# Softmax probabilities of two row blocks in four turned by DMA transposes instead of TensorE, and multiplied by the values in fp16 parts

## The chip, the core and the metric

One core of a Trainium2 chip runs the whole kernel. The metric is the device time of one execution, in microseconds, and the time before is the median of three runs. All times of rows are from one profiled execution of the same kernel.

## What is computed

The input is x with 16 graphs of 512 nodes and 64 features, and one 512 x 512 weighted adjacency matrix. Four graph layers follow each other, each added to its input and normalised over the features. The change touches the second layer alone, the attention layer:

```python
def gat_layer(x, graph, W, b):
    h = x @ W
    s = jnp.einsum('bnd,bmd->bnm', h, h) * graph
    s = jnp.where(s == 0.0, NEG_INF, s)
    a = jax.nn.softmax(s, axis=2)
    return jnp.einsum('bnm,bmd->bnd', a, h) + b
heads = jax.vmap(lambda W, b: gat_layer(flow_x, graph, W, b))(Wh, bh)   # 8 heads of 128
x = leaky_relu(concatenation of the heads)
out = gat_layer(x, graph, W_out, b_out)                                 # one layer of 64
return leaky_relu(out)
```

## The kernel before, in words

**Units and steps.** The attention layer is cut into units of four steps. In the first phase ("heads") a unit is one graph with a pair of heads (e = 0, 1): 64 units. In the second phase ("out") it is a pair of graphs: 8 units. A step l is one block of 128 query rows (i = l % 4) of unit u = l // 4. It has two 512-wide rows of scores, one for each e. Four units are one graph of the first phase, and eight units (two graphs) are one turn of a hardware loop; the first turn and the second phase are written out.

**One step.** PE makes the scores of both e in a pair of PSUM banks: four bf16 matmuls of the mask (L963), then six fp16 matmuls (L973). DVE multiplies them by the adjacency, keeps them in one of eight slots of the buffer E and takes the row maximum (`scale_max`, L723). POOL negates the maximum (`negate`, L439). ACT takes the exponential and its sum (`exps`, L547). DVE inverts the sum (`recip`, L734). POOL multiplies both rows by it (`norm`, L445: two instructions of 512 elements). PE turns the 128 x 512 block of each e into 4 blocks of keys by 128 queries, as 16 fp32 transposes of 64 x 128 into two PSUM banks (`turn`, L988). ACT (`probs_low`, L555) and DVE (`probs_high`, L740) each copy one of those banks to the fp32 buffer PT.

**One unit.** PE multiplies the values by the turned probabilities: 8 fp32 matmuls of 512 columns, seen as 16 instructions, the two e side by side in the columns of the array (`times_values`, L1003). ACT and DVE split the result into two fp16 parts (L560, L745). PE multiplies by the head's weights (`head_out`, L1014), ACT and DVE add the bias and apply the leaky ReLU (L567, L752), and PE multiplies by W_out (`add_h2`, L1024). PE also makes the left side of the scores of a later unit (`left`, L932 to L934), which ACT and DVE split (L540, L715).

**Once for each graph** POOL makes two fp16 parts of x, each doubled (`double`, L425 and L427, the buffer XD), and a compact fp32 copy of the values (`values`, L433, XF). SP turns XD by two DMA transposes of 128 KB (`turn_columns`, L297), for which the first `left` of the graph waits.

**In the out phase** PE writes the values of a pair by rows (L1033, L1034), ACT copies them (`rows_sb`, L579, XV2), ACT takes the product back whole (L585), and after it DVE adds the bias (`take_out`, L764) and applies the leaky ReLU with two SBUF inputs (`leaky`, L773). POOL adds x (`add_x`, L451).

**What sets the order.** Each engine executes in order. `slot` (L207) writes out one slot for each step, and the number LAG of an operation says at how many slots behind its step it stands in its engine's program: 8.3 for `turn` puts the turn of step l into slot l + 8, and the fraction orders the operations of a slot. LAG sets the order on an engine and no time. Across engines only semaphores hold. So in slot s POOL executes `norm` of step s - 7 and `negate` of step s - 5, and PE executes `scores` of step s - 4 and `turn` of step s - 8.

The lines that the change touches: the arena's layout (L151 to L169), `probs` (L255), `turn_columns` (L290), `double` (L418), POOL's attention (L454), `probs_low` (L551), `rows_sb` (L576), `scale_max` (L717), `probs_high` (L736), `turn` (L977), `times_values` (L992).

Of the kernel before, what the change touches and what calls it, by code (L numbers as in the profile page):

```python
# [13 lines left out]
B = 16  # L14
# [3 lines left out]
H = 8  # L18
# [11 lines left out]
ARENA = 37568  # L30
# [10 lines left out]
    pm_rows xv2 no_ps g2 lr r1  # L41
# [12 lines left out]
    "cat_small": 14.5, "keep_high": 16.3, "rows_sb": 11.95,  # L54

    "left_low": 3.9, "recip": 6.9, "scale_max": 5.15, "probs_high": 8.85, "u_low": 13.35,
    "cat": 14.2, "keep_low": 17.0, "take_out": 14.8, "leaky": 16.2,

    "columns": 0.6,

    "double": 0.15, "values": 1.4, "negate": 5.8, "norm": 7.2, "add_x": 17.0,
# [14 lines left out]
XT_LANDED = ("xt_even", "xt_odd")  # L76
UNIT_STEPS = NB * UNITS
# [8 lines left out]
def build(nc, x, adj, net, wh, bh, w_out, b_out, w2, b2, w_self, w_nb, b3, out):  # L86
    with ExitStack() as ctx:
# [64 lines left out]
        G2 = arena[:, 0:NB * COLS].rearrange("p (i c) -> p i c", i=NB)  # L152
        XH = part(N, F16).rearrange("p (g n) -> p g n", g=2)
        XL = part(N, F16).rearrange("p (g n) -> p g n", g=2)
        XF = part(2 * NB * F).rearrange("p (g j f) -> p g j f", g=2, j=NB)
        XD = part(N, F16).rearrange("p (k i t f) -> p k i t f", k=2, i=NB, t=2)
# [8 lines left out]
        LR = part(2 * NB * F).rearrange("p (i c) -> p i c", i=NB)  # L165
        PT = part(4 * NB * N).rearrange("p (q e j n) -> p q e j n", q=2, e=2, j=NB)
# [26 lines left out]
        class At:  # L193


            def __init__(self, phase, it):
                self.heads = phase == "heads"
                self.it = it
                self.base = STEPS * it if self.heads else STEPS * (B // 2)
                self.twice = 2 * STEPS * it if self.heads else 2 * STEPS * (B // 2)  # L200
                self.ubase = H * it if self.heads else H * (B // 2)
                self.ctwice = 2 * H * it if self.heads else 2 * H * (B // 2)
# [52 lines left out]
        def probs(u, i, h):  # L255

            return PT[:, u % 2].rearrange("p e j (i h c) -> p j e i h c", i=NB, h=2)[:, :, :, i, h, :]
# [13 lines left out]
        def _(sp):  # L271
# [18 lines left out]
            def turn_columns(at, u):  # L290
                if u % 4 == 0:
# [3 lines left out]
                    for k, (made, dst) in enumerate((("xdh", XH), ("xdl", XL))):  # L295
                        wait(sp, made, b + 1)
                        sp.dma_start_transpose(out=dst[:, g, :].rearrange("p (i n) -> p i n", i=NB),  # L297
                                               in_=XD[:, k].rearrange("p i t f -> p (i t f)")).then_inc(S[XT_LANDED[g]], 16)

            attention(sp, [], [(turn_columns, "columns")], [])  # L300
# [52 lines left out]
        def _(pool):  # L353
# [64 lines left out]
            def double(at, u):  # L418
                if u % 4 == 0:
# [4 lines left out]
                    wait(pool, XT_LANDED[(u // 4 + 1) % 2], 32 * (at.it + (u // 4 - 1) // 2 + 1))  # L424
                    pool.tensor_copy(XD[:, 0], both).then_inc(S["xdh"], 1)  # L425
                    wait(pool, "xdh", b + 1)
                    pool.tensor_tensor(XD[:, 1], both, XD[:, 0], ALU.subtract).then_inc(S["xdl"], 1)  # L427
# [20 lines left out]

            def add_x(at, u):
# [4 lines left out]
            attention(pool, [(norm, "norm"), (negate, "negate")], [(double, "double"), (values, "values")],  # L454
# [14 lines left out]
        def _(act):  # L469
# [80 lines left out]

            def probs_low(at, l):  # L551
                u, i = l // NB, l % NB
                wait_at_ends(act, "av_ps", at.ubase + u - 1)
                wait(act, "t_ps", at.base + l + 1)
# [21 lines left out]
            def rows_sb(at, u):  # L576
                wait_at_ends(act, "av_ps", at.ubase + u - 1)
                act.wait_ge(S["pm_rows"], u + 1)
                act.activation(XV2[:, u % 2], bU.rearrange("p (e j f) -> p e j f", e=2, j=NB), ACT.Copy)\  # L579
                    .then_inc(S["xv2"], 1)  # L580
# [6 lines left out]
            attention(act, [(probs_low, "probs_low"), (exps, "exps")],  # L587
# [23 lines left out]
        def _(dve):  # L611
# [104 lines left out]

            def scale_max(at, l):  # L717
                r = l % RING
                wait_at_ends(dve, "t_ps", at.base + l - RING + 1)
# [16 lines left out]
            def probs_high(at, l):  # L736
                u, i = l // NB, l % NB
                wait_at_ends(dve, "av_ps", at.ubase + u - 1)
                wait(dve, "t_ps", at.base + l + 1)
# [343 lines left out]
```

## Time and profile before

| | us |
|---|---|
| median of 3 runs | 1226.07 |
| lowest and highest | 1225.37, 1230.37 |
| the profiled execution | 1227.49 |
| its span, first to last instruction | 1225.6 |
| mean granted clock of TensorE, share of full speed | 0.985 |

The page of the profile gives busy time for each engine: PE is TensorE's matmuls, PEld its weight loads, DVE is VectorE, ACT ScalarE, POOL GpSimd, SP the queue that issues DMAs. Busy time leaves out what an engine waits, but also the gap of some tens of ns between two instructions. The attention layer reaches from about 105 us to about 1071 us of the span. Its 64 units of heads end at about 964 us, and within a loop turn one unit looks like the next.

### The profile page before, as it was taken

The numbers are of one execution on the slowest core, as the hardware profiler recorded it, in microseconds if no ns is written. First come the engines' busy times: TensorE is split into PE (matmuls) and PEld (weight loads), VectorE is DVE, ScalarE is ACT, GpSimd is POOL, SyncE is SP. The second block draws the span as 40 slices with busy tenths as digits, with TensorE's granted clock in tenths as the row PEclk, the third lists the DMA queues.
The fourth block names the chain that finished last, engine by engine and source line by source line (L and its number), as shares of the span: only waits on it lengthen the run. The fifth ranks groups of instructions, "written<-read, shape, count | busy, mean of one in ns | idle before, by whom it ended". The sixth has DMA issues, their size and how long they took to land.

```text
span 1225.6 us, 30884 instructions
## 1 busy us (share of the span) xinstructions
PE 1138.8 (93%) x10900; PEld 573.1 (47%) x10936; DVE 904.5 (74%) x2269; ACT 820.2 (67%) x1874; POOL 592.3 (48%) x1035
## 2 busy tenths in 40 slices
PE   6996999999999999899999999989999999889984
PEld 5552444444444444444444444444444444466472
DVE  6166878877878778777877877877787777575767
ACT  4344788787878778778877877877887776532131
POOL 2044545545555554555555454554544455453426
PEclk9998999999999999999999999999999999999997
DMA  6000000000000000100000000000000000000002
GB/s 142 1 1 9 10 2 10 10 2 11 2 10 2 10 10 2 11 2 10 5 7 10 2 11 2 10 11 2 10 1 2 1 2 2 1 1 1 1 1 68
DMA packets 39497, 12.44 MB, mean 10 GB/s; under 512 B 37840, under 2 KB 38864, under 8 KB 39376
## 3 DMA queue, kind: packets, MB, share of 16 engines
q1 hardware_dynamic: 39376, 10.63, 4.4%
q8 instruction: 100, 1.64, 0.5%
q14 instruction: 21, 0.17, 0.1%
HBM read 4.33 MB, written 2.10 MB: 5 GB/s over the span
## 4 chain that ended last, share of the span: by engine, by line
PE 64%; DVE 13%; ACT 12%; issue 8%; POOL 3%; DMA 1%; DVEq 0%; SPq 0%; ACTq 0%; POOLq 0%
PE PS L1003 21%; PE PS L988 11%; PE PS L973 8%; ACT arena L547 7%; PE PS L963 6%; PE PS L1024 6%; PE PS L888 5%; DVE arena L752 5%; PE PS L869 4%; ACT arena L567 3%; DVE arena L723 1%; DVE arena L675 1%; PE PS L856 1%; POOL arena L393 1%; POOL arena L463 1%
## 5 line engine op out<-in xcount | busy, mean ns | idle before, releaser
L445 POOL TENSOR_SCALAR arena<-arena,rinv 128x512 f32<-128x512 f32 x576 | 400.6, 695 | 422.0 <-DVE rinv L734 391.7
L547 ACT ACTIVATE arena<-arena,negm 128x512 f32<-128x512 f32 x576 | 411.0, 718 | 50.9 <-POOL negm L439 46.9
L723 DVE CUSTOM_DVE_ANT_0 arena<-PS,ADJX 128x512 f32<-128x512 f32 x576 | 370.4, 681 | 4.7 <-PE PS L973 2.8
L988 PEld LDWEIGHTS PS<-ident,arena 64*128 64x128 f32 x4608 | 186.8, 138 | 181.7 <-issue 170.5
L1003 PE MATMUL PS<-arena 128*64 128x512 f32 x1152 | 264.4, 601 | 1.6 <-issue 0.8
L988 PE MATMUL PS<-ident,arena 64*128 64x64 f32 x4608 | 233.2, 229 | 23.1 <-issue 15.3
L973 PE MATMUL PS<-arena 64*128 64x512 f16 x1728 | 237.9, 378 | 0.0
L740 DVE COPY arena<-PS 128x512 f32<-128x512 f32 x288 | 197.4, 686 | 25.1 <-PE PS L988 24.4
L555 ACT ACTIVATE arena<-PS 128x512 f32<-128x512 f32 x288 | 170.8, 593 | 47.2 <-PE PS L988 44.3
L963 PE MATMUL PS<-MASK,IM 64*128 64x512 bf16 x1152 | 176.2, 379 | 2.7 <-DVE arena L715 1.5
L745 DVE TENSOR_TENSOR arena<-PS,arena 128x512 f16<-128x512 f32 x64 | 44.3, 692 | 160.8 <-ACT arena L560 160.8
L1003 PEld LDWEIGHTS PS<-arena 128*64 128x64 f32 x1152 | 77.3, 137 | 155.6 <-issue 155.2
L973 PEld LDWEIGHTS PS<-arena 64*128 64x128 f16 x1728 | 93.7, 94 | 94.0 <-issue 1.7
L547 ACT ACTIVATION_READ_ACCUMULATOR arena<-arena,negm 128x1 f32 x576 | 111.1, 193 | 0.0
L560 ACT ACTIVATE arena<-PS 128x512 f16<-128x512 f32 x64 | 38.3, 598 | 100.4 <-PE PS L1003 100.4
L888 PE MATMUL PS<-arena,ATh 128*128 128x512 f16 x320 | 95.2, 379 | 3.3 <-ACT arena L528 1.2
L752 DVE SCALAR_TENSOR_TENSOR arena<-PS,bhP,arena 128x512 f32<-128x512 f32 x128 | 90.2, 747 | 3.3
L567 ACT ACTIVATE arena<-PS,bhS 128x512 f32<-128x512 f32 x128 | 80.0, 676 | 0.2 <-PE PS L1014 0.2
L1024 PE MATMUL PS<-arena,WO 128*64 128x512 f32 x256 | 69.1, 617 | 11.1 <-DVE arena L752 11.0
L439 POOL TENSOR_TENSOR negm<-zero,mx 128x2 f32<-128x2 f32 x288 | 58.5, 203 | 36.6 <-DVE mx L723 16.2
L869 PE MATMUL PS<-BD,arena 128*128 128x128 f32 x448 | 58.2, 284 | 4.5 <-DVE arena L655 4.0
L888 PE MATMUL PS<-arena,ATl 128*128 128x512 f16 x160 | 60.6, 379 | 0.0
(121 smaller groups left out, 1095.4 us busy)
## 6 DMA issues: line engine op xcount, KB each, us to landing
X<-in_x_dram SPq DMA_DIRECT2D x8, 256.0 KB, 5.0
out_dram<-X SPq DMA_DIRECT2D x3, 512.0 KB, 3.8
arena<-in_adj_dram SPq DMA_DIRECT2D x1, 1024.0 KB, 6.0
arena<-in_L_gnn_Wh_dram SPq DMA_DIRECT2D x2, 256.0 KB, 3.8
arena<-arena SPq DMA_TRANSPOSE x32, 2.3
out_dram<-X SPq DMA_DIRECT2D x2, 256.0 KB, 2.6
arena<-in_L_gnn_W_out_dram SPq DMA_DIRECT2D x1, 256.0 KB, 3.6
arena<-in_L_gnn_weight_dram SPq DMA_DIRECT2D x2, 80.0 KB, 3.9
```

Of the source, the lines that this page charges most:

```text
L445: last = pool.tensor_scalar(E[:, r, e, :], E[:, r, e, :], rinv[:, r, e:e + 1], P_SCALE, ALU.mult, ALU.mult)
L547: last = act.activation(E[:, r, e, :], E[:, r, e, :], ACT.Exp, bias=negm[:, r, e:e + 1], accum_out=rsum[:, r, e:e + 1])
L555: act.activation(probs(u, i, 0), turned(0), ACT.Copy).then_inc(S["p_low"], 1)
L723: dve.tensor_tensor_reduce(out=E[:, r, e, :], in0=scores_of(l)[e], in1=ADJX[:, l % NB, :], scale=1.0, scalar=-3.0e38, op0=ALU.mult, op1=AL ...
L740: dve.tensor_copy(probs(u, i, 1), turned(1)).then_inc(S["p_high"], 1)
L752: dve.scalar_tensor_tensor(C32[:, u % 2, e, :], product_of(u)[e], bhP[:, h:h + 1], CS[:, e, :], ALU.add, ALU.max).then_inc(S["c_sb"], 1)
L888: last = pe.matmul(PS[:, c, :], left[:, j, bass.ds(P * i, P)], right[:, q, j, halfc(c)], start=(k == 0), stop=(k == 3 * NB - 1))
L963: pe.matmul(bS[e], IM[r, F - F * h:F - F * h + P], MASK[r, i, h, :], start=(h == 0), stop=False, tile_position=(F * e, 0))
L973: last = pe.matmul(bS[e], left_part[r, u % 2, block], right, start=False, stop=(way == 2), tile_position=(F * e, 0))
L988: last = pe.transpose(turned(h)[:, j, e, :], E[rows, r, e, P * j:P * j + P], ident[rows, rows], tile_position=(F * h, 0))
L1003: last = pe.matmul(bU[HALF_ROWS[e]], v, PT[:, u % 2, e, j, :], start=(j == 0), stop=(j == NB - 1), tile_position=(0, F * e))
L1024: last = pe.matmul(bH[HALF_ROWS[e]], WO[:, 2 * p + e, :], C32[:, u % 2, e, :], start=(p == 0), stop=(p == 3), tile_position=(0, F * e))
```

## The change

Steps 0 and 2 of each unit (`SENT`) no longer take the way over PE, ACT and DVE. Steps 1 and 3 do as before. For the sent steps:

- Step 0: ACT copies both normalised rows (1024 elements) to fp16 (`high_0`), and DVE subtracts that from E and writes the remainder in fp16 (`low_0`, both inputs in SBUF, 1024 elements).
- Step 2: POOL does both (`halves_2`): a cast of 1024 elements and two subtractions of 512.
- SP turns each of the four fp16 blocks of 128 x 1024 by a DMA transpose of 256 KB into PT16 (`send`): four for each unit.
- `times_values` multiplies the turned steps 1 and 3 in fp32, 8 matmuls of 256 columns, then waits for the transposes and does the sent ones in fp16: 24 matmuls of 256 columns (three products of parts for each block of keys and each e).
- XD gets two places, and its parts serve as fp16 values of the heads phase. In the out phase ACT makes one more copy of the values, in fp16 (`rows_sb`), and DVE the remainder (`rows_low`, both inputs in SBUF, 512 elements).
- The numbers in LAG change throughout.

```diff
-    "left": 2.2, "scores": 4.6, "turn": 8.3, "times_values": 12.85, "add_h2": 15.25,
-    "head_out": 14.1, "rows": 12.45,
-    "left_high": 3.2, "exps": 6.05, "probs_low": 8.9, "u_high": 13.85,
-    "left_low": 3.9, "recip": 6.9, "scale_max": 5.15, "probs_high": 8.85, "u_low": 13.35,
-    "columns": 0.6,
-    "double": 0.15, "values": 1.4, "negate": 5.8, "norm": 7.2, "add_x": 17.0,
+    "left": 1.8, "scores": 4.2, "turn": 7.8, "times_values": 12.65, "add_h2": 14.75,
+    "head_out": 13.7, "rows": 12.15,
+    "high_0": 8.95, "left_high": 2.55, "exps": 6.15, "probs_low": 8.3, "u_high": 13.25,
+    "low_0": 9.0, "rows_low": 11.9, "left_low": 2.95, "recip": 6.75, "scale_max": 4.9, "probs_high": 8.7, "u_low": 13.45,
+    "columns": 2.3, "send": 11.5,
+    "halves_2": 8.1, "double": 0.05, "values": 4.9, "negate": 5.4, "norm": 7.25, "add_x": 19.45,
...
+            def send(at, l):
+                u, i = l // NB, l % NB
+                if i in SENT:
+                    wait(sp, "av_ps", at.ubase + u - 1)
+                    for k, made in enumerate((("b0_hi", "b0_lo"), ("b2_hi", "b2_lo"))[i // 2]):
+                        wait(sp, made, at.ubase + u + 1)
+                        sp.dma_start_transpose(out=PT16[:, u % 2, k, :, :, i // 2, :].rearrange("p e j n -> p (e j) n"),
+                                               in_=P16[:, u % 2, i // 2, k].rearrange("p e m -> p (e m)"))\
+                            .then_inc(S[BLOCKS_LANDED[u % 2]], 16)
...
+            def halves_2(at, l):
+                if i == SENT[1]:
+                    wait(pool, "av_ps", at.ubase + u - 1)
+                    wait(pool, "s_norm", at.base + l + 1)
+                    pool.tensor_copy(P16[:, u % 2, 1, 0], E[:, r]).then_inc(S["b2_hi"], 1)
+                    wait(pool, "b2_hi", at.ubase + u + 1)
+                    for e in (0, 1):
+                        last = pool.tensor_tensor(P16[:, u % 2, 1, 1, e, :], E[:, r, e, :], P16[:, u % 2, 1, 0, e, :],
+                                                  ALU.subtract)
+                    last.then_inc(S["b2_lo"], 1)
...
+            def high_0(at, l):
+                if i == SENT[0]:
+                    wait(act, "av_ps", at.ubase + u - 1)
+                    wait(act, "s_norm", at.base + l + 1)
+                    act.activation(P16[:, u % 2, 0, 0], E[:, l % RING], ACT.Copy).then_inc(S["b0_hi"], 1)
...
             def probs_low(at, l):
+                if i in SENT:
+                    return
...
+            def low_0(at, l):
+                if i == SENT[0]:
+                    wait(dve, "b2_lo", at.ubase + u)
+                    wait(dve, "b0_hi", at.ubase + u + 1)
+                    dve.tensor_tensor(P16[:, u % 2, 0, 1], E[:, l % RING], P16[:, u % 2, 0, 0], ALU.subtract)\
+                        .then_inc(S["b0_lo"], 1)
...
             def turn(at, l):
+                if l % NB in SENT:
+                    return
...
             def times_values(at, u):
...
                 for j in range(NB):
                     for e in (0, 1):
+                        pe.matmul(columns[HALF_ROWS[e], 1], v, PT[:, u % 2, e, j], start=(j == 0), stop=(j == NB - 1),
+                                  tile_position=(0, F * e))
+                wait(pe, BLOCKS_LANDED[u % 2], 64 * (H // 2 * at.it + u // 2 + 1) if at.heads else
+                     64 * (H // 2 * (B // 2) + u // 2 + 1))
+                for j in range(NB):
+                    for way in range(3):
+                        for e in (0, 1):
+                            part_v, part_p = (0, 1, 0)[way], (0, 0, 1)[way]
+                            v = XD[:, g, part_v, j, 0, :] if at.heads else XV16[:, u % 2, part_v, e, j, :]
+                            last = pe.matmul(columns[HALF_ROWS[e], 0], v, PT16[:, u % 2, part_p, e, j],
+                                             start=(j == 0 and way == 0), stop=(j == NB - 1 and way == 2),
+                                             tile_position=(0, F * e))
```

## Rows read from the trace of the kernel before

**Rows 1.** The page: busy time of each engine, share of the span.
```profile
PE 1138.8 (93%) x10900; PEld 573.1 (47%) x10936; DVE 904.5 (74%) x2269; ACT 820.2 (67%) x1874; POOL 592.3 (48%) x1035
```
**Rows 2.** Stretches: us, busy us of PE, PEld, DVE, ACT, POOL, PEclk, DMA share, GB/s.
```profile
500.00:512.95 12.95, 10.06 (x106) 4.57 (x106) 8.23 (x23) 7.60 (x19) 7.72 (x14) 1.00 0.25 23
512.95:525.90 12.95, 12.76 (x141) 5.98 (x137) 10.25 (x28) 10.27 (x25) 6.35 (x12) 1.00 0.01 3
```
**Rows 3.** Timeline of ACT: L560, once for each unit, six units apart; L585 likewise.
```profile
525.65 0.60 ACT L560 ACTIVATE arena<-PS 128x512 f16<-128x512 f32 x1 [1.64 <-PE PS L1003]
...
603.34 0.60 ACT L560 ACTIVATE arena<-PS 128x512 f16<-128x512 f32 x1 [1.63 <-PE PS L1003]
...
976.61 0.60 ACT L585 ACTIVATE arena<-PS 128x512 f32<-128x512 f32 x1 [0.34 <-PE PS L1003]
...
1058.57 0.60 ACT L585 ACTIVATE arena<-PS 128x512 f32<-128x512 f32 x1 [0.55 <-PE PS L1003]
```
**Rows 4.** The chain of waits in a unit of heads, and at a loop turn.
```profile
520.23 0.71 PE PS L988 x16
...
521.37 0.65 PE PS L973 x6
522.02 3.58 PE PS L1003 x16
...
610.85 2.83 issue
```
**Rows 5.** Timeline of POOL about the parts of a graph.
```profile
558.75 0.61 POOL L425 CAST arena<-X 128x512 f16 x1
559.51 1.16 POOL L427 TENSOR_TENSOR arena<-X,arena 128x512 f16<-128x512 f16 x1 [0.15 <-POOL arena L425]
560.76 1.46 POOL L445 TENSOR_SCALAR arena<-arena,rinv 128x512 f32<-128x512 f32 x2
...
562.60 1.46 POOL L445 TENSOR_SCALAR arena<-arena,rinv 128x512 f32<-128x512 f32 x2
564.12 0.40 POOL L433 COPY arena<-X 128x256 f32 x1
564.49 0.20 POOL L439 TENSOR_TENSOR negm<-zero,mx 128x2 f32<-128x2 f32 x1
```
**Rows 6.** Timeline of the out phase: DVE's L773 between two POOL instructions.
```profile
999.48 0.69 POOL L445 TENSOR_SCALAR arena<-arena,rinv 128x512 f32<-128x512 f32 x1
999.73 0.98 DVE L773 SCALAR_TENSOR_TENSOR arena<-arena 128x512 f32<-128x512 f32 x1
1000.25 0.51 POOL L439 TENSOR_TENSOR negm<-zero,mx 128x2 f32<-128x2 f32 x1
1000.79 1.28 POOL L451 TENSOR_TENSOR arena<-arena,X 128x512 f32<-128x512 f32 x1
```
**Rows 7.** Durations by line and shape, ACT and DVE: count, then busy us, mean ns.
```profile
L555 ACT ACTIVATE arena<-PS 128x512 f32<-128x512 f32 x288 | 170.8, 593 | 47.2 <-PE PS L988 44.3
L512 ACT ACTIVATE arena<-arena 128x1024 f32<-128x1024 f32 x12 | 12.6, 1054 | 32.7 <-POOL arena L393 32.7
L740 DVE COPY arena<-PS 128x512 f32<-128x512 f32 x288 | 197.4, 686 | 25.1 <-PE PS L988 24.4
L791 DVE SCALAR_TENSOR_TENSOR arena<-arena 128x1024 f16<-128x1024 f32 x3 | 3.6, 1215 | 0.0
```
**Rows 8.** Transposes: SP's issue time, and GB/s in 40 slices of 0.1 us.
```profile
L297 SPq DMA_TRANSPOSE arena<-arena x32: 1188/1190/1284, 100.3 to 880.9; - x32
DMA to landing us min/median/max: 2.3/2.3/4.3
GB/s 0 0 0 0 0 0 0 0 0 0 0 0 0 0 0 0 105 266 292 292 261 90 6 1 0 0 0 0 0 92 246 289 292 271 113 8 1 0 0 0
```
**Rows 9.** Timeline of POOL: two of the four norms of one unit, with their waits.
```profile
579.61 1.47 POOL L445 TENSOR_SCALAR arena<-arena,rinv 128x512 f32<-128x512 f32 x2 [3.47 <-DVE rinv L734]
...
582.95 1.46 POOL L445 TENSOR_SCALAR arena<-arena,rinv 128x512 f32<-128x512 f32 x2 [1.60 <-DVE rinv L734]
```

More of the change, by code:

```diff
@@ L76 @@
 XT_LANDED = ("xt_even", "xt_odd")
+BLOCKS_LANDED = ("b_even", "b_odd")
+SENT = (0, 2)
 UNIT_STEPS = NB * UNITS
@@ L199, in __init__ @@
                 self.base = STEPS * it if self.heads else STEPS * (B // 2)
+                self.half = STEPS // 2 * it if self.heads else STEPS // 2 * (B // 2)
                 self.twice = 2 * STEPS * it if self.heads else 2 * STEPS * (B // 2)
@@ L452, in add_x @@
                     .then_inc(S["r1"], 1)
-            attention(pool, [(norm, "norm"), (negate, "negate")], [(double, "double"), (values, "values")],
+            attention(pool, [(norm, "norm"), (negate, "negate"), (halves_2, "halves_2")], [(double, "double"), (values, "values")],
                       [(add_x, "add_x")])
@@ L585, in take_u @@
                 act.activation(US[:, u % 2, :], bU, ACT.Copy).then_inc(S["u_lo"], 1)
-            attention(act, [(probs_low, "probs_low"), (exps, "exps")],
+            attention(act, [(probs_low, "probs_low"), (exps, "exps"), (high_0, "high_0")],
                       [(left_high, "left_high"), (u_high, "u_high"),
@@ L737, in probs_high @@
                 u, i = l // NB, l % NB
+                if i in SENT:
+                    return
                 wait_at_ends(dve, "av_ps", at.ubase + u - 1)
-                wait(dve, "t_ps", at.base + l + 1)
+                wait(dve, "t_ps", at.half + l // 2 + 1)
                 dve.tensor_copy(probs(u, i, 1), turned(1)).then_inc(S["p_high"], 1)
@@ L773, in leaky @@
                 dve.scalar_tensor_tensor(LR, g, SLOPE, g, ALU.mult, ALU.max).then_inc(S["lr"], 1)
-            attention(dve, [(scale_max, "scale_max"), (recip, "recip"), (probs_high, "probs_high")],
+            attention(dve, [(scale_max, "scale_max"), (recip, "recip"), (probs_high, "probs_high"), (low_0, "low_0")],
                       [(left_low, "left_low"), (u_low, "u_low"), (cat, "cat"),
                        (keep_low, "keep_low")],
-                      [(left_low, "left_low"), (take_out, "take_out"), (leaky, "leaky")])
+                      [(left_low, "left_low"), (rows_low, "rows_low"), (take_out, "take_out"), (leaky, "leaky")])
             norm_rows(1, lambda k: dve.wait_ge(S["r1"], HB // 2 if k < 2 else HB))
@@ L977, in turn @@
             def turn(at, l):
-                k = at.base + l
+                if l % NB in SENT:
+                    return
+                k = at.half + l // 2
                 r = l % RING
```

69 lines of the change are left out of this document (45 added, 24 removed).

## The prediction

> **What bounds the kernel now.** I read the page first [rows 1]: PE is busy for 93% of the span, DVE for 74%, POOL for under half. That is an average, so I went to one regular unit of heads [rows 2]: within 12.95 us PE is busy for 12.76, ACT and DVE for some 10.3 each, POOL for 6.35. The period comes from rows six units apart [rows 3]: (603.34 - 525.65) / 6 = 12.95 us. In the out phase it is (1058.57 - 976.61) / 6 = 13.66. The chain of waits shows why: turn, mask, scores and values follow each other on PE without a gap [rows 4]. So PE bounds the heads phase, 64 units of 12.95 us, and POOL has the most room: in one unit two of its norms waited 3.47 and 1.60 us for DVE's `recip` [rows 9]. Once in eight units, at a loop turn, the chain shows a gap of which one stands here, 2.83 us [rows 4]; I leave these gaps as they are.
>
> **PE, for each unit.** Two of four turns go: each is 0.71 us of the chain [rows 4], so -1.4. The values' product took 3.58 us for 16 instructions of 512 columns [rows 4]. Half the columns in fp32 are half of that, 1.79. The fp16 part has 24 matmuls of 256 columns. The six of L973 take 0.65 us as three pairs of 512 columns side by side, 0.22 a pair [rows 4], so twelve pairs of 256 columns take 1.3, if pairs sharing rows go side by side in fp16 as they do in L1003. If they do not, it is 2.6. I take 1.3, since L1003 is the same placement: 3.1 instead of 3.58, -0.5. PE falls from 12.76 to 10.9 (12.2 at worst).
>
> **ACT and DVE.** ACT loses two copies of 0.59 and gains one of 1024 elements, for which L512 shows 1.05 [rows 7]: 10.1. DVE loses two of 0.69 and gains a two-input 1024-element instruction writing fp16, for which L791 shows 1.22 [rows 7]: 10.1, plus waits. Neither bounds. `low_0` stands right behind `high_0` in the slots (9.0 against 8.95) and can cost DVE up to 1.05 of waiting; DVE has over 2 us of room for it.
>
> **SP and the transposes.** Today a transpose of 128 KB holds SP for 1.19 us and lands 2.3 us from issue, and its bytes pass in 0.6 us at up to 292 GB/s [rows 8]. No row shows one of 256 KB. Bounds: the same 1.19 if the cost is per instruction, 2.38 if it goes by size. I take 2.38: four are 9.5 us, and two small ones for a graph add 0.6 a unit, so SP has 10.1 of work, and the bytes take 4 x 1.2 = 4.8. Hidden, if the period stays above 10.1. Latency: `halves_2` ends, the low part is issued, and lands 2.38 + 1.1 = 3.5 us later. PE first executes the scores of one step, 522.02 - 520.23 - 0.71 = 1.1 [rows 4], and the fp32 part, 1.8; I expect it to come later than that, since it also waits for the norm and the turn of step 3. The graph's own transposes (`turn_columns`) now queue behind `send` of an earlier unit, and `left` may wait for them by a microsecond once in four units, 0.25 a unit, inside PE's new room of about 1.7.
>
> **POOL.** This is where I expect the bound. When POOL has work in hand, a step costs 562.60 - 560.76 = 1.84 us, gaps included [rows 5]: four are 7.36. A graph's parts take 560.76 - 558.75 = 2.01 and 564.49 - 564.12 = 0.37 [rows 5], 0.60 a unit. `halves_2` is new. For its cast of 1024 elements, L425 took 0.61 for 512 and L433 0.40 for 256, which makes 0.21 for each 256 more: 1.04. The wait for its own result costs 0.15, as L427's did. Two subtractions at L427's 1.16 [rows 5] are 2.32, with 0.1 of gaps: 3.6 in all (3.85 if they cost L451's 1.28 [rows 6]). So POOL has 11.55 us of work a unit.
>
> Then there is the port. L773 reads two SBUF inputs. Issued while `norm` ran, it took 0.98 us, where a DVE instruction of 512 elements takes 0.69 [rows 7], and POOL's next instruction, issued behind it, took 0.51 instead of 0.20 [rows 5, 6]: neither proceeds while the other holds it. The Trainium skill has this as a rule (SBUF — State Buffer, Who interferes with whom): a DVE instruction with two SBUF inputs and a GpSimd instruction that reads SBUF exclude each other for the whole instruction. It speaks against this change; without it POOL's 11.55 would be the sum. `low_0` is such an instruction, and no operation of the heads phase is one today. In L773, 0.54 us passed from `norm`'s end to its own end; 1024 elements take twice that, 1.07. Bounds: nothing, if it falls into a time in which POOL waits anyway, and 1.07. I take 1.07, since an engine that bounds has no idle time for it. 11.55 + 1.07 = 12.6 us a unit, against PE's 12.95.
>
> **The sum.** Heads: 64 x (12.6 - 12.95) = -22. Out phase: POOL has 7.36 + 1.37 (`add_x`) + 3.6 + 1.07 + 0.53 (`rows_low`) + 0.31 (`leaky`, as now) = 14.2 against 13.66, 8 x 0.5 = +4. At the end, `norm` of the last step stands behind `halves_2`, which nothing covers any more: +3. The profiled execution's 1227.5 - 22 + 4 + 3 = 1212.5. The median lies 1.4 below it: 1211.
>
> **Rivals.**
> 1. *POOL gets its work done in the shadows.* The lock falls into waits, and POOL's 11.55 bounds. Heads: 64 x (11.6 - 12.95) = -86, the out phase saves its lock too: 1226 - 86 - 3 = 1137 at best, 1180 where half of the lock stays and engines wait for each other. For it: POOL waited in each unit until now. Against: at 11.6 us all waits are gone.
> 2. *The step behind `halves_2` (slower).* POOL is in order. `norm` of step 3 and two `negate` stand behind 3.6 us of `halves_2`. PE's turn of step 3 waits for that norm, and the scores behind it, and so `scale_max`, from which `negate` gets its next work; `exps` of the delayed steps come late, and `recip` with them. POOL then works for 12.6 us and still waits once a unit. Price: today two of a unit's norms wait 3.47 and 1.60 us [rows 9]. Half of the shorter wait left over gives 13.4 a unit, all of it 14.2: 1226 + 64 x 0.45 = + 29, or + 80, and 7 for the ends, 1262 to 1313. It decides from where the leftover wait passes 0.24 us (12.84 a unit). For it: the burst is more than one slot of 3.2 us, and four engines at over 80% have little to catch up with. Against: E has eight slots, and probabilities and fp16 parts have two places, so stations may drift by some steps.
> 3. *The transposes bound.* If 256 KB hold SP for over 3 us, or bursts of fetches delay them, PE waits inside `times_values`: 4 x 3 + 0.6 = 12.6, and with waits 13: 1226 + 3 + 7 = 1236.
>
> **How the numbers follow.** Forecast: 0.42, its own range 1196 to 1232 (12.35 to 12.9 a unit). Rival 1: 0.22. Rival 2: 0.28, reaching from 1227 (12.84) to 1313, part of it within half a per cent. Rival 3: 0.08. Half a per cent (6 us) is about what a measurement of this kernel can tell from no change. Faster by more: 0.29 of the forecast's 0.42 and all of rival 1, 0.51. Within: 0.10 of the forecast, 0.04 of rival 2 and 0.03 of rival 3, 0.17. Slower: 0.03, 0.24 and 0.05, 0.32. The range that holds 8 in 10 takes the upper part of rival 1 and the lower part of rival 2: 1165 to 1262.
>
> **The clock.** The granted clock stood at 1.00 even in a stretch in which PE was busy for 10.06 of 12.95 us [rows 2], so at 10.9 of 12.6 I expect it to stay at the level of 2.4 GHz.
>
> **What would show it.** Right: the period of L560's successor is 12.6 us; PE's busy time a unit falls to about 11 with waits ahead of the turn of step 3; POOL has 11 us of busy time a unit and hardly waits for L734; POOL's instruction beside `low_0` is stretched by 0.5 to 1.07 us; each transpose holds SP for about 2.4 us. Wrong: POOL idle for over a microsecond a unit at a period under 12 (rival 1), POOL waiting on `recip` or on `scale_max` at a period above 13 (rival 2), or PE waiting for a DMA in front of its fp16 matmuls (rival 3). A product in fp16 that takes 2.6 us instead of 1.3 would make PE 12.2 and move the period only a little.

## The result, and the profile after

| | before | after |
|---|---|---|
| median of 4 runs, us | 1225.72 | 1193.39 |
| lowest and highest | 1224.12, 1230.37 | 1192.78, 1195.46 |
| the profiled execution | 1227.49 | 1193.24 |
| its span | 1225.6 | 1191.4 |
| mean granted clock | 0.985 | 0.975 |

The ratio of after to before is 0.9734 [0.9713, 0.9755]: 32 us less, where the forecast had 15, and 17.6 us under its 1211.0. 1193.39 also lies under the forecast's own range of 1196 to 1232, above the 1137 to 1180 that rival 1 names.

From the page of the kernel after, the lines that answer to [rows 1], to the transposes of [rows 8], and two of the new operations:

```profile
PE 1058.0 (89%) x10360; PEld 581.1 (49%) x10360; DVE 933.9 (78%) x2205; ACT 811.3 (68%) x1810; POOL 885.9 (74%) x1251
...
PE 32%; POOL 18%; DVE 17%; issue 17%; ACT 14%; DMA 1%; DVEq 0%; POOLq 0%; ACTq 0%; SPq 0%
...
L477 POOL TENSOR_TENSOR arena<-arena 128x512 f16<-128x512 f32 x144 | 163.7, 1157 | 9.4
...
L764 DVE TENSOR_TENSOR arena<-arena 128x1024 f16<-128x1024 f32 x72 | 109.9, 1526 | 1.2 <-ACT arena L588 0.8
...
arena<-arena SPq DMA_TRANSPOSE x320, 2.7
```

L477 are the subtractions of `halves_2`, L764 is `low_0`. PE's busy time fell by 81 us, POOL's rose by 294, and the chain of work (second line) is shared by four engines.

**Where the time went** shows in the copy of each unit's product, L560 before and L601 after. The view of this one line, of the kernel before:

```profile
L560 ACT ACTIVATE arena<-PS x64: 597/598/598, 130.2 to 962.9; 128x512 f16<-128x512 f32 x64
```

and of the kernel after:

```profile
L601 ACT ACTIVATE arena<-PS x64: 572/597/597, 132.2 to 923.9; 128x512 f16<-128x512 f32 x64
```

The first product comes 2.0 us later. The 63 intervals behind it took 832.7 us and now take 791.7: 41.0 less. From there to the last copy of the out phase (1067.8 before, 1033.5 after) it is 104.9 and 109.6: 4.7 more. The rest is equal within 0.1. That makes -34.2, the difference of the spans.

The stretch of one graph, four units of heads, in the kernel after (columns as in [rows 2]):

```profile
309.33:358.76 49.43, 45.72 (x504) 23.68 (x502) 43.17 (x110) 40.64 (x94) 43.73 (x64) 1.00 0.41 92
```

A unit is 49.43 / 4 = 12.36 us, where it was 12.95. In turn the four take 13.6 (the one in which POOL makes the graph's parts), 11.7, 12.2 and 11.9. 63 x 0.59 = 37 of the 41 us. The other 4 are the loop turns. Six units at a turn are longer than the rest, 15.2 to 17.4 us before and 14.8 to 16.6 after; what stands above 63 regular units is 16.9 us before (832.7 - 63 x 12.95) and 13.0 after.

The timeline of POOL in the kernel after, from one `low_0` to the next, answers to [rows 5, 9]:

```profile
569.79 1.46 POOL L464 TENSOR_SCALAR arena<-arena,rinv 128x512 f32<-128x512 f32 x2
571.33 1.05 POOL L458 TENSOR_TENSOR negm<-zero,mx 128x2 f32<-128x2 f32 x1
572.32 1.03 POOL L474 CAST arena<-arena 128x1024 f16<-128x1024 f32 x1
573.49 2.27 POOL L477 TENSOR_TENSOR arena<-arena 128x512 f16<-128x512 f32 x2
575.86 1.46 POOL L464 TENSOR_SCALAR arena<-arena,rinv 128x512 f32<-128x512 f32 x2
...
579.84 1.46 POOL L464 TENSOR_SCALAR arena<-arena,rinv 128x512 f32<-128x512 f32 x2 [0.42 <-DVE rinv L795]
...
583.21 1.05 POOL L458 TENSOR_TENSOR negm<-zero,mx 128x2 f32<-128x2 f32 x1
```

and DVE's `low_0` at the start of it:

```profile
570.75 1.56 DVE L764 TENSOR_TENSOR arena<-arena 128x1024 f16<-128x1024 f32 x1
```

The 3.47 and 1.60 us of waiting in a unit have become 0.42. `halves_2` takes 575.86 - 572.32 = 3.54. The `negate` issued behind `low_0` takes 1.05 instead of 0.20. With the prediction's other terms POOL's sum would be 7.36 (four steps) + 0.60 (a graph's parts) + 3.54 + 0.85 = 12.35, and the unit is 12.36. That the two agree to 0.01 is luck. The waits of POOL in the stretch of four units above are these (in total, times, longest):

```profile
POOL arena L464 <- DVE rinv L795: 1.3, 3, 0.5
```

So a unit has 0.3 us of waiting that the sum leaves out. From start to start in the same stretch, a step without its waits and without the lock takes 1.77 us and not 1.84. POOL has 12.1 us of work a unit and waits for 0.3.

### The profile page after: what moved, and what is told of

Read it like the earlier page. It is cut to its first block, busy times and chain, and to the rows that moved or that the text cites. A ratio compares the mean times of both kernels' runs of the same rounds, so it can differ in the third digit from the quotient of the medians.

```text
span 1191.4 us, 30733 instructions
## 1 busy us (share of the span) xinstructions
PE 1058.0 (89%) x10360; PEld 581.1 (49%) x10360; DVE 933.9 (78%) x2205; ACT 811.3 (68%) x1810; POOL 885.9 (74%) x1251
## 4 chain that ended last, share of the span: by engine, by line
PE 32%; POOL 18%; DVE 17%; issue 17%; ACT 14%; DMA 1%; DVEq 0%; POOLq 0%; ACTq 0%; SPq 0%
POOL arena L464 9%; ACT arena L579 8%; PE PS L1071 6%; PE PS L951 5%; PE PS L1036 5%; DVE arena L784 4%; PE PS L932 4%; PE PS L1080 4%; PE PS L1026 3%; PE PS L1053 3%; DVE arena L803 2%; ACT arena L601 2%; POOL arena L477 2%; POOL negm L458 2%; PE PS L1102 2%
## 5 line engine op out<-in xcount | busy, mean ns | idle before, releaser
L464 POOL TENSOR_SCALAR arena<-arena,rinv 128x512 f32<-128x512 f32 x576 | 418.1, 726 | 88.0 <-DVE rinv L795 46.3
L477 POOL TENSOR_TENSOR arena<-arena 128x512 f16<-128x512 f32 x144 | 163.7, 1157 | 9.4
L1071 PE MATMUL PS<-arena 128*64 128x256 f32 x1152 | 149.5, 404 | 11.7 <-issue 7.4
L458 POOL TENSOR_TENSOR negm<-zero,mx 128x2 f32<-128x2 f32 x288 | 101.5, 352 | 33.7 <-DVE mx L784 10.8
L1053 PEld LDWEIGHTS PS<-ident,arena 64*128 64x128 f32 x2304 | 83.9, 138 | 83.8 <-issue 83.8
L1053 PE MATMUL PS<-ident,arena 64*128 64x64 f32 x2304 | 102.7, 229 | 12.9 <-POOL arena L464 12.8
L764 DVE TENSOR_TENSOR arena<-arena 128x1024 f16<-128x1024 f32 x72 | 109.9, 1526 | 1.2 <-ACT arena L588 0.8
L795 DVE RECIPROCAL rinv<-rsum 128x2 f32<-128x2 f32 x288 | 46.4, 161 | 79.0 <-ACT arena L579 42.9
L1080 PE MATMUL PS<-arena 128*64 128x256 f16 x1728 | 108.0, 274 | 0.0
L803 DVE COPY arena<-PS 128x512 f32<-128x512 f32 x144 | 98.0, 681 | 9.4 <-PE PS L1053 9.4
L1080 PEld LDWEIGHTS PS<-arena 128*64 128x64 f16 x1728 | 97.3, 111 | 13.0 <-issue 1.6
L1026 PEld LDWEIGHTS PS<-MASK,IM 64*128 64x128 bf16 x1152 | 43.9, 96 | 96.7 <-DVE mx L784 65.1
L815 DVE SCALAR_TENSOR_TENSOR arena<-PS,bhP,arena 128x512 f32<-128x512 f32 x128 | 89.9, 744 | 0.0
```

The costliest lines, as they stand in the source:

```text
L458: pool.tensor_tensor(negm[:, r, :], zero[:, :], mx[:, r, :], ALU.subtract).then_inc(S["s_neg"], 1)
L464: last = pool.tensor_scalar(E[:, r, e, :], E[:, r, e, :], rinv[:, r, e:e + 1], P_SCALE, ALU.mult, ALU.mult)
L477: last = pool.tensor_tensor(P16[:, u % 2, 1, 1, e, :], E[:, r, e, :], P16[:, u % 2, 1, 0, e, :], ALU.subtract)
L803: dve.tensor_copy(probs(u, i, 1), turned(1)).then_inc(S["p_high"], 1)
L1026: pe.matmul(bS[e], IM[r, F - F * h:F - F * h + P], MASK[r, i, h, :], start=(h == 0), stop=False, tile_position=(F * e, 0))
L1053: last = pe.transpose(turned(h)[:, j, e, :], E[rows, r, e, P * j:P * j + P], ident[rows, rows], tile_position=(F * h, 0))
```

## Does GpSimd bound, and by what

The theory: POOL's sum is the period, and `low_0` stretches it by the port. Rivals: PE still bounds, or a chain of waits over several engines. Each ratio below is against the kernel before on the same chip.

**one_input.** `low_0` keeps its place and its size, but reads one SBUF input: it writes a copy, and the remainder is left out.

```diff
-                    dve.tensor_tensor(P16[:, u % 2, 0, 1], E[:, l % RING], P16[:, u % 2, 0, 0], ALU.subtract)\
-                        .then_inc(S["b0_lo"], 1)
+                    with nc.allow_low_precision(reason="one element"):
+                        dve.reduce_sum(P16[:, u % 2, 0, 1], E[:, l % RING].unsqueeze(3), AX).then_inc(S["b0_lo"], 1)
```

> The remainder of step 0 is left out: VectorE writes an fp16 copy of the 1024 elements instead, as a reduction over one element, which reads one SBUF input and not two. Same place, same waits, about the same length (1.2 us). Theory A (GpSimd bounds the unit, and 0.85 us of its 12.4 are the port held by the two-input instruction): GpSimd's negate behind it falls from 1.04 to 0.20 us, the unit from 12.4 to 11.6 us, and with 72 units the time by 45 to 60 us, to 1135 to 1150. Theory B (TensorE, busy for 11.4 of 12.4 us a unit, bounds): within 6 us of 1193. Theory C (GpSimd bounds but the next engine stands close behind): between the two, 1150 to 1180.

Measured: 1170.45 us, 0.9526 [0.9497, 0.9555]. The time lies in the band of theory C. The units take 12.4, 11.7, 11.8 and 11.8, mean 11.90. In four units in a row no `negate` or `norm` is stretched any more. The second SBUF input was worth 0.46 us a unit and not 0.85, because something else stands at 11.76 in three of the four. The 0.46 is not POOL's relief alone: DVE's own instruction got shorter too, from 1.53 to 1.22 us. The chain of waits of this run shows it, from one product's copy to the next:

```profile
559.48 0.61 ACT arena L601
...
560.72 0.68 DVE arena L803
...
561.47 0.59 DVE arena L784
...
562.67 1.33 DVE arena L815 x2
...
564.05 1.08 PE PS L1102 x4
565.13 0.64 PE PS L1053 x16
...
566.20 0.65 PE PS L1036 x6
...
567.36 0.65 PE PS L1036 x6
568.01 1.88 PE PS L1071 x16
569.89 1.32 PE PS L1080 x24
...
571.24 0.61 ACT arena L601
```

POOL has no line in it. ACT and DVE take the product back, DVE does a turn's copy, two rows of scores and the leaky ReLU (L815), and PE then has `add_h2`, a turn, two steps of scores and both products in line. In these 11.76 us PE is busy for 11.41, so PE's own work stands right under this chain.

**pe_light** leaves out two of the three fp16 products, PE work alone.

```diff
-                    for way in range(3):
+                    for way in range(1):
...
```

> Two of the three fp16 products of parts are left out (high by low and low by high): 16 matmuls of 256 columns less a unit, 0.88 us of TensorE. Theory A (GpSimd bounds): within 10 us of 1193, and TensorE waits more. Theory B (TensorE bounds): 72 x 0.88 = 63 us less, 1130. Theory C: 1160 to 1183.

Measured: 1201.75, 0.9773 [0.9722, 0.9823]; units 13.4, 12.4, 12.7 and 12.3. PE had less work and the units got no shorter, so PE does not bound the kernel after. The ratio is even 0.4% above that of the kernel after, though the two intervals overlap. The trial is not clean: the granted clock fell at each of the six loop turns of this run, and once more among the regular units between two turns. In one such stretch the engine had been busy for 8.13 of the 10 us before:

```profile
350.00:360.00 10.00, 9.67 (x77) 3.87 (x75) 8.27 (x26) 8.27 (x19) 7.46 (x13) 0.83 0.24 54
```

There six score matmuls took 1.49 us instead of 0.81 and `add_h2` 1.77 instead of 1.08. With the mask's four that is 1.7 us for eight units, from which the edit took 8 x 0.88 = 7.0, so the clock does not explain why nothing came through.

**pool_light** takes work from POOL alone: the two subtractions become copies.

```diff
-    last = pool.tensor_tensor(P16[:, u % 2, 1, 1, e, :], E[:, r, e, :], P16[:, u % 2, 1, 0, e, :], ALU.subtract)
+    last = pool.tensor_copy(P16[:, u % 2, 1, 1, e, :], E[:, r, e, :])
```

> GpSimd's two subtractions of step 2 become two copies of 512 elements to fp16 (the remainder is left out, its place holds the value again). By the rows of one cast (0.61 us for 512) GpSimd loses 2 x 0.55 = 1.1 us a unit; no other engine changes. Theory A (GpSimd bounds): 30 to 60 us less, as far as TensorE's 11.4 us of busy time lets it, 1133 to 1163. Theory B (TensorE bounds): within 10 us of 1193.

Measured: 1174.54, 0.9547 [0.9521, 0.9574]; units 13.3, 11.7, 11.8 and 11.8, mean 12.13. That lies above the band of theory A and below that of theory B. `halves_2` got 1.1 us shorter, and a unit of heads only 0.2 on average (12 us in all; the first product came 2.3 us earlier, and the out phase took 3.0 less). Its timeline of POOL shows the lock again, now beside a `norm`, and POOL waiting:

```profile
560.05 1.47 POOL L464 TENSOR_SCALAR arena<-arena,rinv 128x512 f32<-128x512 f32 x2 [0.75 <-DVE rinv L794]
...
561.89 2.33 POOL L464 TENSOR_SCALAR arena<-arena,rinv 128x512 f32<-128x512 f32 x2
```

2.33 instead of 1.46: 0.87, the same price as on `negate`. Three of the four units stop at the same 11.8; the one with the graph's parts stays at 13.3.

**pool_both** has the edits of one_input and of pool_light together.

> Both cuts of GpSimd's new load together, the one-input copy for the remainder of step 0 and the copies for that of step 2 (both remainders are left out): GpSimd's sum a unit falls from 12.35 to 10.4 us. If the chain over all engines is the next bound: regular units of 11.76 in all positions but perhaps that with a graph's parts, mean 11.8 to 11.95, 1160 to 1170. If GpSimd still bounds: the unit falls by another 0.5 to 1, 1130 to 1155.

Measured: 1166.75, 0.9503 [0.9454, 0.9551]; units 12.4, 11.7, 11.8 and 11.8, the pattern of one_input. POOL has 1.1 us a unit less to do and nothing follows in the units. Beside pool_light, the second SBUF input costs 0.9 us in the unit with the graph's parts and nothing in the other three. So POOL's work with its lock sets the pace of the kernel after, at 12.36, and 0.6 us below stands a chain over ACT, DVE and PE.

**relief_late** asks whether `add_h2` one slot later would loosen that chain (one_input, and 14.75 made 15.75).

```diff
-    "left": 1.8, "scores": 4.2, "turn": 7.8, "times_values": 12.65, "add_h2": 14.75,
+    "left": 1.8, "scores": 4.2, "turn": 7.8, "times_values": 12.65, "add_h2": 15.75,
```

> The kernel with the one-input copy for the remainder of step 0 (the remainder is left out), and W_out's product (add_h2) one slot later on TensorE (15.75 instead of 14.75). That kernel's regular unit of 11.76 us is the chain product, two copies, probabilities, scale_max, bias, W_out's product, two steps of scores, product. Theory D: without W_out's product ahead of those scores the chain loses its closing link, and the unit falls to the next bound, TensorE's busy time of 11.0 to 11.4: 1150 to 1163 against 1170. Rival (TensorE itself bounds at 11.76): within 4 us of 1170.

Measured: 1177.35, 0.9568 [0.9545, 0.959]; units 12.4, 12.7, 11.8 and 12.1. It did not help, if anything the contrary; the expectation missed. The regular units got longer, while the six at a loop turn fell to between 13.4 and 14.1 us from 14.6 to 16.7. One unit of four still takes 11.76, and the chain of waits of such a unit does not pass `add_h2`: it goes over `head_out`, the bias, an exponential and `scale_max`. In that unit PE waits only twice, for 0.28 and 0.19 us. So it is not the place of `add_h2` that holds the 11.76. PE's own work, 11.3 to 11.4 us in these units, is the nearest candidate; no run took work from POOL and from PE together, and what holds the 11.76 stays open.

## The other rivals of the prediction

**cast_on_act** moves the cast of step 2 to ACT, and puts `halves_2` one slot later. It takes 1.2 us from POOL and adds a wait in front of the rest of `halves_2`: the mechanism of rival 2.

```diff
-    "halves_2": 8.1,
+    "halves_2": 9.1,
...
-                    pool.tensor_copy(P16[:, u % 2, 1, 0], E[:, r]).then_inc(S["b2_hi"], 1)
...
-                if i == SENT[0]:
+                if i in SENT:
...
-                    act.activation(P16[:, u % 2, 0, 0], E[:, l % RING], ACT.Copy).then_inc(S["b0_hi"], 1)
+                    act.activation(P16[:, u % 2, i // 2, 0], E[:, l % RING], ACT.Copy)\
+                        .then_inc(S[("b0_hi", "b2_hi")[i // 2]], 1)
```

> The cast of step 2 moves from GpSimd to ScalarE, a slot ahead of GpSimd's two subtractions. The whole result is computed. GpSimd loses 1.03 us and a gap a unit, ScalarE gains 1.05 (from 10.2 to 11.2 us busy). Theory A: the unit falls by 0.9 to 1.1 us as far as the next engine lets it, 1193 less 45 to 70, 1123 to 1150. Theory B (TensorE): no gain beyond 10 us. Theory C (a second engine close behind GpSimd, or the longer way over ScalarE): 1155 to 1200.

Measured: 1358.61, 1.1053 [1.1023, 1.1083], far outside what any theory gave. The waits of POOL and of ACT, in total, times, longest:

```profile
POOL arena L474 <- ACT arena L585: 182.4, 72, 3.3
```

```profile
ACT arena L576 <- POOL negm L458: 207.6, 95, 3.5
```

L474 are now the subtractions, L585 is ACT's cast. In each of the 72 units POOL waits 2.5 us for ACT, with norms and negates behind it, and ACT waits for those negates in its exponentials: a loop of two in-order engines. Units took 14.4 to 16.7. Rival 2 names a real cost, larger than it was priced. In the change `halves_2` waits for nobody but POOL itself. Whether another place in the order would have spared cast_on_act its waits was not tried.

**sent_halves** sends eight transposes of 128 KB for a unit instead of four of 256 KB.

```diff
-    sp.dma_start_transpose(out=PT16[:, u % 2, k, :, :, i // 2, :].rearrange("p e j n -> p (e j) n"),
-                           in_=P16[:, u % 2, i // 2, k].rearrange("p e m -> p (e m)"))
+    for e in (0, 1):
+        sp.dma_start_transpose(out=PT16[:, u % 2, k, e, :, i // 2, :], in_=P16[:, u % 2, i // 2, k, e])
...
```

> Each transpose of 128 x 1024 is sent as two of 128 x 512, eight a unit instead of four. The bytes stay; each 512-wide one held the queue for 1.19 us before. Theory A (the transposes lie in cover): the queue's issue time rises from 5.5 to 10.1 us a unit, and the time stays within 10 us of 1193, unless the second half lands over 1 us after the matmuls want it. Rival 3 (the transposes bound): each further issue counts, 2 to 4 us a unit, over 1300.

Measured: 1218.34, 0.9903 [0.9875, 0.993], 1.7% above the kernel after, more than the 10 us of theory A, and far below the 1300 of rival 3. The view of `send`'s line, first of the kernel after, then of this run:

```profile
L313 SPq DMA_TRANSPOSE arena<-arena x288: 1231/1232/2558, 117.2 to 1022.7; - x144
```

```profile
L314 SPq DMA_TRANSPOSE arena<-arena x576: 1188/1260/2707, 119.0 to 1051.3; - x192
```

and its longest wait for a transfer, in total, times, longest:

```profile
PEld PS L1081 <- DMA arena<-arena: 47.8, 50, 2.3
```

A transpose holds SP for 1.23 us at 256 KB, and for 1.19 to 1.26 at 128 KB: the price is for one instruction. Eight are 10 us a unit, still under the period, yet PE's weight loads waited for a transfer 50 times, 48 us in all: the transfers cost time before SP is full.

## How much of it is the order

The change does two things: new work for half of the steps, and new numbers in LAG. Two runs take them apart. **old_new_lags** is the kernel before with the new order:

```diff
-    "left": 2.2, "scores": 4.6, "turn": 8.3, "times_values": 12.85, "add_h2": 15.25,
+    "left": 1.8, "scores": 4.2, "turn": 7.8, "times_values": 12.65, "add_h2": 14.75,
...
```

> The kernel before the change, with the order of operations (the numbers in LAG) of the kernel after. If the new order brings part of the gain by itself: below 1220. Theory A (TensorE bounded before, in every order that keeps it fed): within 8 us of 1226, or slower.

**old_order** is the kernel after with the old numbers for all operations that both have:

```diff
-    "left": 1.8, "scores": 4.2, "turn": 7.8, "times_values": 12.65, "add_h2": 14.75,
+    "left": 2.2, "scores": 4.6, "turn": 8.3, "times_values": 12.85, "add_h2": 15.25,
...
-    "halves_2": 8.1, "double": 0.05, "values": 4.9, "negate": 5.4, "norm": 7.25, "add_x": 19.45,
+    "halves_2": 8.1, "double": 0.05, "values": 4.9, "negate": 5.8, "norm": 7.2, "add_x": 19.45,
```

> The kernel after the change, with the numbers in LAG of the kernel before for every operation that both have (keep_low, add_x, columns, double and values stay as changed, and so do the new operations). Theory D (the work and the order count together: a chain over all engines from the values' product to W_out's product and back is what each order shortens or not): slower than 1193 by 20 to 150 us. Theory A (GpSimd's 12.4 us of work bound in any order that feeds it): within 10 us of 1193.

| | old order | new order |
|---|---|---|
| old work | 1; unit 12.95 | 1.0567 [1.0538, 1.0597]; unit 13.7 |
| new work | 1.0258 [1.023, 1.0287]; unit 13.3 | 0.9734 [0.9713, 0.9755]; unit 12.36 |

Either alone makes the kernel slower. Of the 69 us that the new order alone adds to the 63 intervals, 23 stand at the six loop turns, whose units take 20.6 to 20.8 us. In old_order POOL has the same work as in the kernel after, and ACT waits for its `negate`:

```profile
ACT arena L579 <- POOL negm L458: 181.4, 95, 3.8
```

In the kernel after that wait is 59.0 us. POOL itself waits 74.8 us for `recip` and 53.6 for `scale_max`, where it is 46.3 and 10.8 in the kernel after. That is rival 2 come true, at 13.3 a unit, between the 12.84 from which it decides and the 13.4 of its lower price. What the forecast had argued from sums of work holds only once the order is made anew for it.

## What bounded the kernel before

**b_pe_light** takes one of three score products from the kernel before, 0.87 us of PE a unit.

```diff
-                for way in range(3):
+                for way in (0, 2):
```

> The kernel before the change with one of three score products left out (two matmuls of 512 columns a step, 0.22 us, 0.87 us a unit). Theory A (TensorE alone bounded the heads phase before, at 12.76 of 12.95): the unit falls by 0.8 to 0.87, 64 to 72 units, 50 to 62 us less, 1164 to 1176, and the gap of TensorE at a loop turn stays 2 to 3 us. If the loop gap is hidden as soon as TensorE has room: 10 us more are gained, 1154 to 1166. Rival (the chain product, exponentials, bias, W_out bounds as well): under 25 us less.

Measured: 1215.02, 0.9883 [0.9855, 0.9911]. The unit went to 12.7, not to 12.1.

**b_few_turns** takes 1.1 us of PE at another place: steps 0 and 2 keep 2 of their 16 transposes.

```diff
-                for e in (0, 1):
-                    for j in range(NB):
+                for e in (0, 1) if l % 2 else (0,):
+                    for j in range(NB) if l % 2 else (0,):
```

> The kernel before with the turns of steps 0 and 2 cut to 2 of their 16 transposes (the other blocks are left out, all copies and waits stay): 2 x 0.57 = 1.1 us less of TensorE a unit, the largest thing the change takes from it, and nothing given to others. Leaving out one score product (0.87 us) took only 0.23 from the unit and cost more at the loop turns. Theory D (turns stand in the chain that closed at 12.7): the unit falls by 0.5 to 1.1, 1165 to 1200. Theory A' (before, the chain stood at 12.7 whatever TensorE loses): unit 12.7, 1210 to 1218.

Measured: 1220.6, 0.9917 [0.9895, 0.9939], unit 12.8. Both stop at nearly the same height. The reason stands in the kernel before. Its chain of waits, from one product to the next:

```profile
522.02 3.58 PE PS L1003 x16
525.60 0.66 PE PS L988 x16
...
526.78 1.51 ACT arena L547 x4
528.29 0.58 ACT arena L567
...
529.57 0.76 DVE arena L752
...
530.37 1.08 PE PS L1024 x4
...
534.99 3.58 PE PS L1003 x16
```

and that of b_few_turns:

```profile
519.51 3.58 PE PS L1003 x16
...
532.29 3.58 PE PS L1003 x16
```

The chain goes over a turn, two exponentials of ACT with their sums, the leaky ReLU in two engines, `add_h2`, two more turns, and the scores of two steps. In the kernel before it closes at 12.97 us, the whole unit, and about 4.1 of them pass on ACT, on DVE and in handovers. PE is busy for 12.73 of the same 12.95 us, with other work beside those 4.1. In b_few_turns the chain closes at 12.78, with one of its turns down to 2 transposes (0.28 us), and PE is busy for 12.24. In b_pe_light it closes at 12.72, with 0.43 us less of scores in it, and PE is busy for 12.09. So the kernel before was held by this chain, with PE's whole work only 0.2 us under it. Work taken from PE alone brought 0.17 and 0.23 us a unit, less than the 0.43 of it that stood in the chain.

## The loop turns, and a better version

**written_out** is the kernel after, **b_written_out** the one before, with the loop's turns written out one behind the other.

```diff
-            for it in loop(eng, 1, B // 2):
+            for it in range(1, B // 2):
```

> The changed kernel with the seven turns of the hardware loop written out one after the other; work and order as they are. The unit at a loop turn takes 14.8 or 16.5 us where the same unit elsewhere takes 13.6. Theory E (TensorE's standstill of 2.5 us is the loop's own, and where the granted clock falls after it 1.7 us more go): both vanish, 7 x 2.2 = 15 us less, 1174 to 1182. Rival (fetching code costs as much in a straight program): within 5 us of 1193 or slower.

> The kernel before with the seven loop turns written out. A unit at a turn takes 15.2 to 15.8 us where others take 12.95. The turns vanish: 7 x 2.4 = 17 us less, 1207 to 1214 beside 1226 to 1230. If the turns are no more than a shift of the same waits: within 5 us.

Measured: 1187.66, 0.9645 [0.9622, 0.9669], and 1210.52, 0.9852 [0.9805, 0.99]. In both the long units at the turns are gone. In the kernel before, the 63 intervals took 16.6 us less, the 16.9 of the turns. In the kernel after they took 6.2 less (785.4), and the expectation missed: the 13.0 of the turns went, but the regular units rose from 12.36 to 12.47 on average. Here the timeline of PE at a turn, first of the kernel after, where the unit is 16.6 us, then of the kernel before:

```profile
594.23 0.61 PE L1026 MATMUL PS<-MASK,IM 64*128 64x512 bf16 x4 [2.49 <-issue]
...
595.42 3.44 PE L1071 MATMUL PS<-arena 128*64 128x256 f32 x16
```

```profile
613.68 0.71 PE L988 MATMUL PS<-ident,arena 64*128 64x64 f32 x16 [2.83 <-issue]
```

Over the six turns PE stands for 2.1 to 2.5 us in the kernel after and for 2.3 to 2.8 in the one before. Behind the turn shown, the fp32 product takes 3.44 us, where the chains show 1.88.

**scaled_parts** takes the two norms of step 0 from POOL: POOL only scales the 128 x 2 reciprocals, and ACT and DVE apply them while they split. It computes the whole result.

```diff
+                if l % NB == SENT[0]:
+                    pool.tensor_scalar(rnorm[:, r, :], rinv[:, r, :], P_SCALE, None, ALU.mult).then_inc(S["s_norm"], 1)
+                    return
...
+                    for e in (0, 1):
+                        last = act.activation(P16[:, u % 2, 0, 0, e, :], E[:, l % RING, e, :], ACT.Identity,
+                                              scale=rnorm[:, l % RING, e:e + 1])
...
+                    for e in (0, 1):
+                        last = dve.scalar_tensor_tensor(P16[:, u % 2, 0, 1, e, :], E[:, l % RING, e, :],
+                                                        rnorm[:, l % RING, e:e + 1], P16[:, u % 2, 0, 0, e, :],
+                                                        ALU.mult, ALU.subtract)
```

> For step 0 GpSimd no longer normalises 1024 elements. It scales the two reciprocals of a row (0.2 us), ScalarE writes the high part from E with that scale (two instructions of 512), and VectorE makes the remainder as E times scale less the high part (two instructions of 512 with two SBUF inputs). The whole result is computed. GpSimd loses 1.25 us a unit. Theory A: down to the next engine, 11.4 to 11.8 a unit, 1193 less 40 to 65, 1128 to 1153. Theory B (TensorE): within 10 us of 1193. Theory C: 1155 to 1185.

Measured: 1187.83, 0.9661 [0.9636, 0.9686]; units 12.3, 12.2, 12.0 and 12.2. It gained, 0.7% by the ratios, but less than theories A and C gave; it lies within the 10 us of theory B, whose cause pe_light speaks against. POOL waits again (1.25 us before one norm of a unit), while ACT and DVE have more to do; which chain holds the unit at 12.2 was not settled.

**both_correct** has scaled_parts and the written-out turns, and computes the whole result too.

> scaled_parts and written_out joined; the whole result is computed. Each alone was 5 us under the changed kernel. If the savings add up: 1172 to 1183. If scaled_parts' even units (12.0 to 12.2) leave no turn loss to win: 1182 to 1190.

Measured: 1172.12, 0.954 [0.9494, 0.9586], units 12.5, 12.0, 12.1 and 12.2. The two savings add up, and it is faster than both kernels of this study.

## Why the prediction was right, and where it was wrong

**PE's relief** was as costed: the two parts of the product take 1.88 + 1.32 = 3.2 in one_input's chain, where 3.1 stood; the pairs in fp16 do go side by side. PE's busy time is 11.4 a unit and not 10.9, and in pe_light 0.88 less brought nothing.

**POOL as the new bound** was right in the main: its work is 12.1 of the 12.36 us, its waits fell to 0.3, and taking work from it alone made the kernel faster (pool_light), though by 0.2 us a unit of the 1.1 taken.

**The step that failed is the port's term of POOL's sum**, "1024 elements take twice that, 1.07", taken as all lost. It measured 0.85 (1.05 - 0.20 on `negate`, 2.33 - 1.46 on a `norm`). The rows held it already [rows 6]: there the lock lasted 0.54 us, and POOL's next instruction took 0.51 instead of 0.20, so it lost 0.31. The 0.23 between the two are the gap and the instruction that POOL would have had anyway. Here the lock lasts from the norm's end at 571.25 to the end of `low_0` at 572.31, 1.06 as predicted, and 1.07 - 0.23 = 0.84. The Trainium skill (SBUF — State Buffer, Who interferes with whom) has the lock as exclusive; the trace agrees, with a two-input instruction of 1.53 us instead of 1.22 and a neighbour of 1.05 instead of 0.20, and the price for the neighbour is the overlap less what it would have used of it. The lock is 0.22 of the 0.26 us between the sum's 12.62 and the unit's 12.36, and `halves_2`, 3.54 instead of 3.6, is 0.06. Two more terms were off by about 0.3 us each and cancel, which is luck: the four steps take 7.1 and not 7.36, and POOL waits for 0.3 that stood at nothing. Over the units that makes 63 x 0.24 = 15 us. The loop turns, left as they were, gave 4 more. Against that, the beginning came 2 us later, and out phase and end took 4.7 where 4 and 3 had been put.

**The premise was half right.** PE had 12.7 us of work in a unit of 12.95, but what closed the unit was a chain through ACT and DVE. Taking 1.1 us of turns from PE alone gained 0.17 a unit (b_few_turns). The chain had to be shortened too, and it was: in one_input a chain from product to product closes at 11.76, with one turn of PE in it where the kernel before has three, and without the exponentials. The forecast never asked for it. That it had the direction right is in part luck: POOL's work came out above the shortened chain.

**Rival 1** was right in that waits hide some work, but not the lock in the kernel after (in pool_light they hide it in three units of four); and its best case, 11.6 us a unit, lay under the chain's 11.76, which no relief of POOL passed. **Rival 2** did not come at its price: the wait left over is 0.3 us a unit. Its path is there all the same. In the chain of waits of the kernel after, PE's turn follows the `norm` that stands behind `halves_2`:

```profile
562.94 1.21 issue
564.15 0.69 POOL arena L464
...
565.76 0.71 PE PS L1053 x16
```

With the old order it came, at 13.3, and with one wait more (cast_on_act) it passed its range. **Rival 3** rested on a price by size; the lower bound of 1.19 held, with 1.23. **The clock** did not stay at the level of 2.4 GHz everywhere: see below.

## What to carry to other kernels

An engine that is busy for 98% of a unit may stand in a chain of waits over other engines that is as long as the unit: follow the chain from one product to the next, or take the engine's work out in a trial and see where the unit stops, before its relief is counted as gain. When two engines exclude each other, price the lock for the neighbour as the stretch that a row shows on its instruction, not as the time of the lock. Where an order is written out by hand, work that moves between engines needs a new order, and the two can only be judged together: here the new work alone cost 2.6%, the new order alone 5.7%, and together they gained 2.7%.

## What the hardware showed that had not been expected

- A DMA transpose from SBUF to SBUF held its queue for 1.23 us at 256 KB and 1.19 at 128 KB, and landed after 2.7 and 2.3 us.
- Behind the standstill at a loop turn the granted clock fell at four of the six turns in the kernel after, and at one of the six in the kernel before. Two turns of the kernel after, 10 us ahead of PE's first instruction behind the standstill and 10 us from it; at the first turn the clock fell, at the second not:

```profile
584.23:594.23 10.00, 6.51 (x59) 2.39 (x56) 8.44 (x22) 8.13 (x19) 9.04 (x14) 1.00 0.54 108
594.23:604.23 10.00, 9.71 (x91) 5.50 (x93) 6.06 (x15) 4.18 (x9) 7.88 (x11) 0.83 0.60 120
...
686.12:696.12 10.00, 6.51 (x59) 2.39 (x56) 8.44 (x22) 8.14 (x19) 9.04 (x14) 1.00 0.56 108
696.12:706.12 10.00, 9.65 (x99) 4.95 (x99) 7.12 (x17) 5.86 (x14) 7.95 (x12) 1.00 0.59 120
```

  and the one turn of the kernel before at which it fell:

```profile
825.86:835.86 10.00, 10.00 (x85) 4.32 (x87) 4.36 (x12) 4.90 (x12) 3.19 (x7) 0.83 0.07 16
```

  A mean of 0.83 over 10 us is 3.4 us at 1.2 GHz and the rest at 2.4. At the first turn the fp32 product took 3.44 us instead of 1.88. The four units with a fall took 16.2 to 16.6 us; the two units at a turn without a fall took 14.8 and 14.9. In the kernel before the one unit is 17.4, beside 15.2 to 15.8. What decides between the two these traces do not show: PE had been busy for 6.51 of the 10 us at both turns above, and for 7.02 ahead of the fall in the kernel before. It fell more often where PE had less work: at all six turns in b_pe_light (units of 16.6 to 16.9), and in pe_light among regular units too.
